# Context kept on chip from the first stage to the third, and the order of the loads

**Trace summary.** The page is one execution under the profiler, slowest core; times in us unless marked ns, Lnnn a source line. Parts: engine busy times, 40 slices in busy tenths (PEclk is TensorE's granted clock), DMA queues, the critical chain, the costliest instruction groups (busy, mean ns, idle before and its releaser), DMA issues.

```text
span 693.3 us, 13033 instructions
## 1 busy us (share of the span) xinstructions
PE 615.6 (89%) x3460; PEld 505.5 (73%) x3461; DVE 482.9 (70%) x1247; ACT 333.7 (48%) x718; POOL 439.0 (63%) x469
## 2 busy tenths in 40 slices
PE   5797679999999999999886999986459999999993
PEld 5684557777777777777664777774459999999992
DVE  3485799999999999999842998985723334343331
ACT  3374456666666666665451677674013323233230
POOL 2121687999999999999760588887034545445441
PEclk9798789999999999999998999997559999999998
DMA  7632000000000000000005777642211111211210
GB/s 231 237 110 83 0 1 0 1 1 1 0 0 0 0 0 0 0 0 0 1 0 198 220 230 219 217 155 76 71 30 37 61 53 48 59 37 55 53 33 8
DMA packets 22030, 43.80 MB, mean 63 GB/s; under 512 B 4269, under 2 KB 14510, under 8 KB 21360
## 3 DMA queue, kind: packets, MB, share of 16 engines
q1 hardware_dynamic: 16704, 28.34, 12.9%
q0 software_dynamic: 3312, 8.13, 4.2%
q10 hardware_dynamic: 1984, 6.98, 2.7%
HBM read 37.14 MB, written 7.21 MB: 64 GB/s over the span
## 4 chain that ended last, share of the span: by engine, by line
PE 40%; DVE 27%; issue 15%; POOL 10%; DMA 3%; ACT 1%; DVEq 1%; POOLq 0%; SPq 0%; ACTq 0%
PE bank L1363 12%; DVE kept_dots L614 8%; PE table_dots L1349 7%; PE kept_dots L1349 6%; DVE region L619 5%; PE table_dots L1222 3%; POOL rstd L477 3%; PE bank L1152 2%; DMA ctxb<-in_ctxT 2%; PE bank L1112 2%; POOL region L507 1%; DVE region L693 1%; POOL xs L509 1%; DVE max_b L678 1%; POOL region L505 1%
## 5 line engine op out<-in xcount | busy, mean ns | idle before, releaser
L440 POOL TENSOR_TENSOR region<-region 128x1024 f32<-128x1024 f32 x64 | 124.8, 1962 | 13.0 <-PE bank L1182 13.0
L526 POOL DMA_INDIRECT region<-normed,index_in x23 | 35.4, 1541 | 85.4 <-DVE region L890 59.9
L448 POOL TENSOR_TENSOR region<-region 128x1088 f32<-128x1088 f32 x32 | 82.2, 2569 | 10.2 <-ACT region L964 10.2
L1363 PE MATMUL bank<-region 128*128 x368 | 83.3, 380 | 0.8 <-DVE region L882 0.8
L614 DVE SCALAR_TENSOR_TENSOR kept_dots<-region,table_dots 128x1024 f32<-128x1024 f32 x64 | 81.6, 1276 | 2.1 <-issue 1.9
L964 ACT ACTIVATE region<-region,rz 128x1088 f32<-128x1088 f32 x64 | 76.3, 1198 | 13.0 <-DVE region L704 7.4
L1173 PEld LDWEIGHTS bank<-xT,region 128*128 128x128 f32 x512 | 65.7, 202 | 16.5 <-ACT region L970 9.0
L619 DVE TENSOR_TENSOR region<-kept_dots,region 128x1024 f32<-128x1024 f32 x64 | 77.3, 1208 | 0.0
L1363 PEld LDWEIGHTS bank<-region 128*128 128x128 f32 x368 | 68.2, 190 | 9.5 <-issue 1.2
L1173 PE MATMUL bank<-xT,region 128*128 128x128 f32 x512 | 66.5, 286 | 7.9 <-ACT region L970 7.9
L1098 ACT ACTIVATE region<-table_dots,region 128x128 f32<-128x128 f32 x96 | 27.4, 368 | 82.3 <-PE table_dots L1349 82.3
(11 more groups left out here) (195 smaller groups left out, 1318.9 us busy)
## 6 DMA issues: line engine op xcount, KB each, us to landing
region<-in_w SPq DMA_DIRECT2D x32, 512.0 KB, 4.8
ctxb<-in_ctxT SPq DMA_DIRECT2D x32, 128.0 KB, 2.1
xs<-in_x SPq DMA_DIRECT2D x16, 128.0 KB, 2.2
tokens<-xs SPq DMA_DIRECT2D x16, 128.0 KB, 4.5
normed<-region SPq DMA_DIRECT2D x16, 128.0 KB, 1.7
region<-in_demb ACTq DMA_DIRECT2D x1, 1024.0 KB, 4.8
region<-in_wup ACTq DMA_DIRECT2D x1, 1024.0 KB, 7.3
region<-in_wdn ACTq DMA_DIRECT2D x1, 1024.0 KB, 8.8
```

Source lines behind the costliest of these rows:

```text
L440: pool.tensor_tensor(score[:, r, h, 0:HID].rearrange("p (a b) -> p a b", b=NK), simE[:, r, h, 0:NX].unsqueeze(2).to_broadcast([P, NX, NK]) ...
L448: pool.tensor_tensor(score[:, q, h + 1], score[:, q, h], score[:, q, h + 1], ALU.add)\
L1363: last = pe.matmul(banks[6][:, 0:D], hTd[:, q, m * P:(m + 1) * P], w2s[:, bass.ds(e, 1), m].rearrange("p a n -> p (a n)"), start=(m == 0), ...
```

**Starting point.**

| what | value |
|---|---|
| median of three runs | 694.27 us |
| profiled execution: own time / span | 695.23 / 693.3 us |
| TensorE busy | 615.6 us (89%) |
| VectorE busy | 482.9 us (70%) |
| GpSimd busy | 439.0 us (63%) |
| ScalarE busy | 333.7 us (48%) |
| granted TensorE clock, mean | 0.939 |
| DMA | 43.80 MB, mean 63 GB/s |
| HBM read / written | 37.14 / 7.21 MB |
| chain by engine | PE 40%, DVE 27%, issue 15%, POOL 10%, DMA 3% |

**Computes.**

```python
x = x + tanh(g_xattn[0]) * L0_xattn(layernorm(x), ctx)   # stage A
x = x + tanh(g_ffn[0])   * L0_ffn(layernorm(x))          # stage B: dense MLP + product-key experts
x = x + tanh(g_xattn[1]) * L1_xattn(layernorm(x), ctx)   # stage C: linear attention
x = x + tanh(g_ffn[1])   * L1_ffn(layernorm(x))          # stage F: 8 experts, one per token

# L0_xattn: trans_q = ctx @ W.T + b;  att = softmax(p @ trans_q.T)
#           out = relu((att @ ctx) @ W.T + b)
# L1_xattn: K = elu(ctx @ Wk.T + bk) + 1;  V = ctx @ Wv.T + bv
#           Q = elu(p @ Wq.T + bq) + 1;    KV = K.T @ V
#           out = layernorm(p + ((Q @ KV) / (Q * K.sum() + eps)) @ Wo.T + bo)
```

**Change tried.** Context gets a tile of its own for each of the 16 tiles, at the start of the scratch region, where `audio` lies in stage C; `audio` of a tile is written after the key and value product of that tile. SyncE's loads of x and context are straight code, each waiting only for the load two tiles before to land; behind them come the weights of stages B and C on the same queue. The loads of `wq` and the keys wait for W and the first context tile, and the product of them moves from TensorE's step 1 to the end of its step 2. TensorE's stage C has no loop, since it takes the context tile by a constant.

```diff
@@ pipeline
-        with eng.Fori(0, loops) as i:
-            for u in range(2):
-                step(2 * i + (first + u), (first + u) % 2, list(range(depth)))
+        if loops:
+            with eng.Fori(0, loops) as i:
+                for u in range(2):
+                    step(2 * i + (first + u), (first + u) % 2, list(range(depth)))
...
-        depth, step, lag, then = then
-        first = depth + depth % 2
+        depth, step, lag, then, *straight = then
+        first = max([depth + depth % 2] + straight)
@@ buffers
-        ctxb = sb("ctxb", [P, 2, KC, P])
+        contexts, at3 = carve(region3, at3, T, KC, P)
@@ block.sync
-            def load_a(t, q, live):
-                wait(sp, ln_bn, t - 1)
+            def load_a(t, q):
+                wait(sp, ld_x[q], loads(t, q) - 16)
                 sp.dma_start(x_at(t), x[tile_of(t)]...).then_inc(ld_x[q], 16)
-                wait(sp, a["tq"], t - 1)
-                sp.dma_start(ctxb[:, q], ctxT[tile_of(t)]...).then_inc(ld_ca[q], 16)
-                if isinstance(t, int) and t == 0:
+                if t == 0:
                     sp.dma_start(w0s, w0).then_inc(ld_w0, 16)
-                    sp.dma_start(colb[:], cols).then_inc(ld_w0, 16)
-                if isinstance(t, int) and t == 1:
+                wait(sp, ld_ca[q], loads(t, q) - 16)
+                sp.dma_start(contexts[:, tile_of(t)]..., ctxT[tile_of(t)]...).then_inc(ld_ca[q], 16)
+                if t == 0:
+                    sp.dma_start(colb[:], cols).then_inc(ld_col, 16)
+                if t == 1:
                     sp.dma_start(rowb[:], rows...).then_inc(ld_a, 16)
                     sp.dma_start(wgates[:], wgate).then_inc(ld_a, 16)
-            pipeline(sp, T, 2, lambda t, q, live: load_a(t, q, live) if 0 in live else None)
+            for t in range(T):
+                load_a(t, t % 2)
+            for dst, src in ((wups, wup), (dembs, demb), (wdns, wdn), (uembs, uemb)):
+                sp.dma_start(dst, src).then_inc(ld_b, 16)
+            for dst, src in ((wkvs, wkv), (wqcs, wqc), (wocs, woc)):
+                sp.dma_start(dst, src).then_inc(ld_cw, 16)
             def load_c(t, q, live):
-                if 0 in live:
-                    if isinstance(t, int):
-                        sp.wait_ge(a["tq"], T)
-                    wait(sp, c["kv"], t - 1)
-                    sp.dma_start(ctxb[:, q], ctxT[tile_of(t)]...).then_inc(ld_cc[q], 16)
@@ block.gpsimd, step_c
                     pool.wait_ge(c["xn"], t)
+                    pool.wait_ge(c["kv"], t)
                     pool.tensor_tensor(audio[:, tile_of(t - 1)]..., xn[:, 1 - q], r_bo, ALU.add)
@@ block.scalar
+            act.wait_ge(ld_w0, 16)
+            act.wait_ge(ld_ca[0], 16)
             act.dma_start(wqs, wq).then_inc(ld_keys, 16)
...
-            act.wait_ge(ld_w0, 32)
+            act.wait_ge(ld_col, 16)
             def step_a(t, q, live):
-                if isinstance(t, int) and t == 2:
+                if isinstance(t, int) and t == 3:
                     act.wait_ge(ld_a, 32)
                     act.activation(gate[:], r_gates, ACT.Tanh).then_inc(gates_done, 1)
-                if isinstance(t, int) and t == 2:
-                    ... the two copies of simw (now at the end of the step)
-                if isinstance(t, int) and 2 <= t < 4:
-                    for dst, src in (((dembs, demb), (wups, wup)), ((wdns, wdn), (uembs, uemb)))[t - 2]:
-                        act.dma_start(dst, src).then_inc(ld_b, 16)
@@ block.scalar, step_b
-                if isinstance(t, int) and t == 0:
-                    for dst, src in ((wkvs, wkv), (wqcs, wqc), (wocs, woc)):
-                        act.dma_start(dst, src).then_inc(ld_cw, 16)
@@ block.tensor
-            pe.wait_ge(ld_w0, 32)
+            pe.wait_ge(ld_w0, 16)
             def step_a(t, q, live):
-                if isinstance(t, int) and t == 1:
-                    ... the product of wqs and keyb (now at the end of step 2)
@@ block.tensor, step_c
-                    pe.wait_ge(ld_cc[q], loads(t, q))
                     wait(pe, c["vb"], t)
                     for k in range(KC):
-                        last = pe.matmul(banks[1][:], ctxb[:, q, k], wkvs[:, k], ...)
+                        last = pe.matmul(banks[1][:], contexts[:, t, k], wkvs[:, k], ...)
...
-            pipeline(pe, T, 4, step_a, then=(5, step_b, LAG_B, (7, step_c, LAG_C, None)))
+            pipeline(pe, T, 4, step_a, then=(5, step_b, LAG_B, (7, step_c, LAG_C, None, T)))
```

More of the change, by code:

```diff
@@ L184, in build @@
         cand, _ = carve(region3, SCRATCH - 2 * HEADS * PAIRS, 2, HEADS, PAIRS)
+        assert at3 <= SCRATCH - 2 * HEADS * PAIRS
         top, at = carve(region1, at, 2, HEADS, TOP)
@@ L201, in build @@
         c_end = at3
+        assert c_end <= SCRATCH - 2 * HEADS * PAIRS
         kexp, at2 = carve(region2, E * IC * D, 2, D)
@@ L303, in build @@
         ld_ca = [sem(f"ld_ca{q}") for q in range(2)]
-        ld_cc = [sem(f"ld_cc{q}") for q in range(2)]
         ld_a = sem("ld_a")
         ld_w0 = sem("ld_w0")
+        ld_col = sem("ld_col")
         ld_keys = sem("ld_keys")
@@ L369, in _ @@
         def _(sp):
-            def load_a(t, q, live):
-                wait(sp, ln_bn, t - 1)
+            def load_a(t, q):
+                wait(sp, ld_x[q], loads(t, q) - 16)
                 sp.dma_start(x_at(t), x[tile_of(t)].rearrange("a p d -> (a p) d")).then_inc(ld_x[q], 16)
-                wait(sp, a["tq"], t - 1)
-                sp.dma_start(ctxb[:, q], ctxT[tile_of(t)].rearrange("a p k n -> (a p) k n")).then_inc(ld_ca[q], 16)
-                if isinstance(t, int) and t == 0:
+                if t == 0:
                     sp.dma_start(w0s, w0).then_inc(ld_w0, 16)
-                    sp.dma_start(colb[:], cols).then_inc(ld_w0, 16)
-                if isinstance(t, int) and t == 1:
+                wait(sp, ld_ca[q], loads(t, q) - 16)
+                sp.dma_start(contexts[:, tile_of(t)].rearrange("p a k n -> p (a k) n"),
+                             ctxT[tile_of(t)].rearrange("a p k n -> (a p) k n")).then_inc(ld_ca[q], 16)
+                if t == 0:
+                    sp.dma_start(colb[:], cols).then_inc(ld_col, 16)
+                if t == 1:
                     sp.dma_start(rowb[:], rows.partition_broadcast(P).rearrange("p a n -> p (a n)")).then_inc(ld_a, 16)
                     sp.dma_start(wgates[:], wgate).then_inc(ld_a, 16)
-            pipeline(sp, T, 2, lambda t, q, live: load_a(t, q, live) if 0 in live else None)
-            def load_c(t, q, live):
-                if 0 in live:
-                    if isinstance(t, int):
-                        sp.wait_ge(a["tq"], T)
-                    wait(sp, c["kv"], t - 1)
-                    sp.dma_start(ctxb[:, q], ctxT[tile_of(t)].rearrange("a p k n -> (a p) k n")).then_inc(ld_cc[q], 16)
+            for t in range(T):
[4 more added lines that the diff above has]
+                sp.dma_start(dst, src).then_inc(ld_cw, 16)
+            def load_c(t, q, live):
                 if 1 in live:
@@ L913, in _ @@
             act.dma_start(keyb[NK:P, :, NK:P], keys[NK:P]).then_inc(ld_keys, 16)
-            act.wait_ge(ld_w0, 32)
+            act.wait_ge(ld_col, 16)
             def step_a(t, q, live):
-                if isinstance(t, int) and t == 2:
+                if isinstance(t, int) and t == 3:
                     act.wait_ge(ld_a, 32)
                     act.activation(gate[:], r_gates, ACT.Tanh).then_inc(gates_done, 1)
-                if isinstance(t, int) and t == 2:
-                    act.wait_ge(simw_mm, 1)
-                    act.activation(simw[:, 0], banks[6][:], ACT.Copy).then_inc(simw_done, 1)
-                    act.activation(simw[:, 1], banks[7][:], ACT.Copy).then_inc(simw_done, 1)
-                if isinstance(t, int) and 2 <= t < 4:
-                    for dst, src in (((dembs, demb), (wups, wup)), ((wdns, wdn), (uembs, uemb)))[t - 2]:
-                        act.dma_start(dst, src).then_inc(ld_b, 16)
                 s, p, r = t - 2, t - 3, 1 - q
@@ L956, in step_a @@
                     act.activation(vws[:, q], banks[2][:, 0:D], ACT.Copy).then_inc(a["vws"], 1)
+                if isinstance(t, int) and t == 2:
+                    act.wait_ge(simw_mm, 1)
+                    act.activation(simw[:, 0], banks[6][:], ACT.Copy).then_inc(simw_done, 1)
+                    act.activation(simw[:, 1], banks[7][:], ACT.Copy).then_inc(simw_done, 1)
             def silu(p, q, h):
@@ L1151, in step_a @@
                         for k in range(KC):
-                            last = pe.matmul(banks[1][:, o * P:(o + 1) * P], w0s[:, k, o * P:(o + 1) * P], ctxb[:, q, k],
+                            last = pe.matmul(banks[1][:, o * P:(o + 1) * P], w0s[:, k, o * P:(o + 1) * P],
+                                             contexts[:, tile_of(t), k].rearrange("p a n -> p (a n)"),
                                              start=(k == 0), stop=(k == KC - 1))
@@ L1158, in step_a @@
```

(10 more changed lines are left out.)

**After the run.** The kernel now needs 1.6% less time.

| kernel | median us | ratio to before, 95% interval |
|---|---|---|
| before | 693.67 (692.86 to 695.5) | |
| after | 682.97 (682.6 to 684.03) | 0.9836 [0.9815, 0.9858] |

The change takes off 10.7 us, 1.6%. The forecast was 681 us, in a range of 675 to 689. The profiled execution took 684.03 us, with a span of 682.3 us and a mean granted clock of 0.953 (before 0.939). Busy times hardly moved (TensorE 611.2 for 615.6 us in the same 3460 matmuls, at the higher mean clock; VectorE 482.7 for 482.9, GpSimd 439.4 for 439.0); DMA moved 41.75 MB for 43.80. So waits and time at the lower clock went, not work.

The account below looks back on a forecast made before the run. The prediction saw the chain of waits run through a context load in the first and third stages, TensorE pacing the first and GpSimd the third afterwards. 694.3 - 10 (first stage) - 3 (third stage) = 681 us, range 675 to 689.

Parts of the forecast that it names:

- First stage, forecast 10 us: First stage: the 10.43 us context-load hole plus some 2 us low clock, less some 2 us for early tiles; 10 us off.
- The 2 us that the forecast set against itself for early tiles at the lower clock: First stage: some 2 us lost because early tiles meet the not yet raised clock and the key matmuls anyway.
- Some 2 us of low clock behind that load: First stage, matmuls after the hole: they take 2.08 us instead of 0.89 at the lower clock; some 2 us saved.
- Third stage, forecast 3 us: Third stage: 4 us of the 4.4 us wait plus 2 of low clock, less GpSimd's limit; 3 us off.
- The term for the wait: Third stage: TensorE waits 5.9 us for its third context tile, 4.37 us on the chain; 4 us counted as saved.
- a tail of the second stage of its own: Third stage: GpSimd, at 6.3 us a tile, may end last through its second-stage tail, cutting the gain to 3 us.
- The low clock behind the wait: Third stage: the 3.78 us of matmuls behind the context wait run at the lower clock; 2 us counted as saved.
- The second stage is only shifted: Stage between the two changed ones: shifted and not changed, with no gain or loss counted.
- The way to the other side: Third stage: expert weights not held back and straight code's instruction fetches slow 16 tiles by 1 us each; 700 us; slower 0.04.

**Why the total came out as forecast, and its two terms did not.**

The main cause of the gain is one wait at the start of the third stage, the linear attention. TensorE waited 5.9 us there for the context of tile 2, whose load stood in SyncE's program behind 1 MB of expert weights that wait for the end of the second stage. Without it the third stage's start took 8.38 us less, out of 10.7 in all; with the context kept on chip, but the first stage's loads in their old order, the kernel took 685.43 us against 694.39. Keeping the context is not what brings it: with all 16 tiles loaded again through two buffers, but each load put ahead of the expert weights, the kernel took 684.77 us. The 2 MB saved are worth nothing that can be seen.

- **First stage, forecast 10 us; wrong.** With the first stage's new order of loads, but the third stage's context loads put back, the kernel gained 3.2 us (691.21 against 694.39), and in the traces before and after the change the stage ends 4.04 us earlier. The forecast rested on a row of the chain of waits, a context load of 10.43 us (15.67 to 26.14 us), and the step that failed is its reading as a hole of that length in TensorE's work. The row is a load from issue to landing, and in that time TensorE still did tile 3's matmuls. TensorE's own waits of that kernel, before 30 us (total, times, longest), say how long it stood idle:

```profile
PE bank L1152 <- DMA colb<-in_cols: 7.1, 1, 7.1
PE bank L1152 <- DMA ctxb<-in_ctxT: 4.6, 2, 3.5
```

  4.6 us (tiles 3 and 4), not 10.43. After the change this wait is gone, and the first context matmuls start at 4.54 us for 7.10, since they no longer wait for the small `cols` load; but part of both was given back by tile 2. The change keeps 4 MB of weights away from the tiles' loads but leaves 774 KB for the rows behind tile 1 and 640 KB of query weights and keys beside it, so x of tile 2 landed 7.72 us after its issue; with the 774 KB two tiles later VectorE could start on it 5.8 us sooner. The matmuls of tile 4 started at 26.14 us before and at 24.52 after, 1.6 us earlier; from there to those of tile 6 it was 7.73 us before (33.87) and 5.30 after (29.82), the other 2.4 us of the 4.04, and that is the low clock of the next point. The 2 us that the forecast set against itself for early tiles at the lower clock were about right: the context matmuls of tiles 1 and 2 took 2.05 and 1.92 us, for 1.06 and 1.13 before.

- **Some 2 us of low clock behind that load, counted as saved; in good part a matter of the execution.** The rows give the stretch in us and its length, the busy us and instructions of TensorE, its weight loads, VectorE, ScalarE and GpSimd, then the granted clock, the DMA share and GB/s. The kernel before, whose TensorE had stood idle for 3.47 and 1.15 us before 26.14 us:

```profile
25.00:30.00 5.00, 3.86 (x17) 3.77 (x18) 1.88 (x8) 1.90 (x9) 0.55 (x1) 0.50 0.37 117
30.00:35.00 5.00, 5.00 (x35) 4.70 (x34) 3.29 (x12) 2.65 (x12) 1.08 (x2) 0.80 0.26 76
```

  The kernel with the reloads put ahead of the expert weights, whose first stage is that of the kernel before:

```profile
25.00:30.00 5.00, 4.66 (x38) 4.29 (x38) 3.96 (x15) 3.46 (x14) 1.10 (x2) 1.00 0.45 134
```

  There the stage ended at 55.10 us, and at 55.27 in the kernel with the context kept and the old order of loads, not at 58.21. So in this stage about 3 us of the trace's difference lay in that one execution; ten others of the kernel before had a mean clock of 0.944 for its 0.939. Half of the 3 us was evened out in the second stage, which took 308.09 us in the kernel before and 309.68 and 309.38 in these two: eight of its matmuls ran at a lower clock in them, as the chains show (reloads ahead, then before):

```profile
88.54 5.81 PE table_dots L1226 x8
```

```profile
91.88 3.70 PE table_dots L1222 x8
```

  At the end of the second stage some 1.5 us of the 3 were left (last matmuls at 366.30 us against 364.78 and 364.65). Why the clock came back at 25 us in two traces and later in the third is open.

- **Third stage, forecast 3 us; mis-sized, 8.38 measured.** Two steps. The term for the wait was taken from the chain, 4.37 us, when TensorE's own wait was 5.9: the chain counts the load only from its issue, and the 1.5 us in which it could not yet be issued are on other rows. And GpSimd, with a tail of the second stage of its own, was thought to take back more than half of the 6.4 us that these 4.4 and 2 of low clock make; it took nothing. The pieces add up: 5.9 of waiting, 3.78 - 1.72 = 2.06 in the key and value matmuls and 1.32 - 0.89 = 0.43 in the next ones, 8.4 us, and that is what came off up to the VectorE piece behind them. GpSimd's pace of 6.3 us a tile in this stage starts behind that VectorE piece, so what comes off in front of it comes off the end, but for the 0.46 us below.

- **The low clock behind the wait; right.** The same stretch before and after, in the columns of above:

```profile
370.00:380.00 10.00, 4.35 (x8) 2.29 (x9) 3.23 (x8) 0.60 (x1) 1.67 (x4) 0.67 0.84 292
```

```profile
370.00:380.00 10.00, 10.00 (x58) 7.72 (x57) 9.32 (x25) 6.08 (x19) 4.28 (x12) 1.00 1.02 399
```

  With the wait the granted clock was 0.67, without it 1.00, and the same four matmuls took 3.78 and 1.72 us, the lower and the higher level (1.2 and 2.4 GHz). The Trainium skill, "TensorE: Matmul & The Clock Gate", section "HAM oscillation — how this bites in real kernels", tells of waits for a DMA that send TensorE back to the lower clock, so that the work behind them starts cold; by that rule the loss is more than the wait, and the traces agree: 5.9 us of waiting and 2.5 behind it.

- **The second stage is only shifted; right for the two kernels.** It took 308.09 us in both. In the other kernels, which leave it as it is, it took 308.09 to 309.68 us, by where the clock fell.

- **The way to the other side, straight code and unchecked expert weights slowing the third stage by 1 us a tile; did not come.** From the VectorE piece at 384.79 us (now 372.37) to the matmuls that seat the tokens (497.86, now 485.90) it is 113.07 us before and 113.53 after: 0.46 us in all, not 1 us a tile. The first 14 loads of expert weights were issued in one burst of 6.87 us, and GpSimd's pace behind it was 6.3 us a tile as before.

The two errors have opposite signs: 10 + 3 was forecast, about 3 + 8.4 came. That the total was only 2 us off is luck: the load queued behind the expert weights was named rightly, but neither term had the size that came. Of the 3 us of the first stage no run says which part comes from the order of the loads, from the earlier first matmuls or from the later key product.

On the queue itself, the Trainium skill, "DMA: Bandwidth & Descriptors", section "Anatomy of one DMA — SWDGE (gpsimd) path", says that DMA engines wait on no semaphore and that any such wait happens on the issuing sequencer before dispatch. That section describes GpSimd's path, and these loads are SyncE's; the traces agree for them: in the kernel before, the context load of tile 2 went out at 371.24 us, right behind the weights at 370.31 that had waited for the second stage, although its buffer was free; with nothing ahead of it, under the same wait for the buffer, it went out at 346.34 us.

**What to carry to other kernels.**

Read a load's cost from the waits of the engine that needs it, not from the chain's DMA row: that row runs from issue to landing, which is too long where the engine still has work, and too short where the issue itself came late. Before making room to keep data on chip, look at what stands ahead of the late load in the program of the engine that issues it; here a change of order gave all that residency gave. And moving the large loads out of the way brings the next largest to the front: 774 KB behind the second tile held up the third one's x by 5.8 us. What that cost the kernel, 1.8 us by the medians, is not settled.

**What the runs showed of the hardware.**

- Loads of 128 KB took 2.1 us (median) from issue to landing over the kernel before, and 10.43 us while 4 MB from ScalarE's queue were under way, with all channels moving 421 GB/s from 15 to 20 us. The Trainium skill, "DMA: Bandwidth & Descriptors", section "Issuing engines are not separate DMA queues", says that DMAs from different engines run on the same DMA engines and interleave; the trace agrees.
- Beside a burst of 7 MB of expert weights, with 399 GB/s from 370 to 380 us, GpSimd's pace was 6.3 us a tile, as before, and the VectorE piece at 372.37 us took 1.48 us, as it had at 384.79.
- After idle times of 3.47 and 1.15 us (kernel before), 3.54 and 1.32 (context kept, old order of loads) and 4.40 and 0.34 (reloads ahead of the weights), TensorE's granted clock from 20 to 25 us was 0.68, 0.66 and 0.66, and from 25 to 30 us 0.50, 1.00 and 1.00. That put the end of the first stage at 58.21, 55.27 and 55.10 us, and half of this difference was gone by the end of the second.
